# Edge loads of row tile 3 and edge biases of row tile 2 moved forward, three quarters of x moved back

### Which function is being tuned?

```
# x: (8, 2048, 256) f32, adj: (2048, 2048) int32
h1, h2, h3 = inp @ W1, inp @ W2, inp @ W3
e = leaky_relu(h1 @ h2.T, 0.2)
e = where(adj > 0, e, NEG_INF)
x1 = layernorm(x + relu(softmax(e) @ h3))          # layer 0
q = (x1 @ W).reshape(B, N, 4, 64)                  # layer 1: four heads
e = leaky_relu(q @ a_src (of the row) + q @ a_dst (of the column), 0.2)
attn = softmax(where(adj > 0, e, NEG_INF))
out = layernorm(x1 + elu(attn @ q))
```

### What does the change do?

In the program of SyncE only the first quarter of x is still loaded ahead of the first low turns; the second follows behind them, the third at the end of turn 0 and the fourth at the end of turn 2. The two loads of tile 3's edges stand one place further forward each (before the first low turn of tile 1, and between the two), and in turn 0 the load of turned edges goes behind the second low turn. On VectorE the bias (2, 0) is made ahead of `low_y`, and the bias (2, 1) where (2, 0) was made before. `load_edges(3, half)` waits for the bias (2, half).

```
--- before.py
+++ after.py
@@ -283,11 +283,11 @@
                 load_edges(1, half)
             sp.dma_start(w_in, W).then_inc(w_loaded, 16)
             sp.dma_start(a_rows.rearrange("p s d -> p (s d)"), a.partition_broadcast(P)).then_inc(w_loaded, 16)
-            for quarter in range(4):
-                load_x(quarter)
+            load_x(0)
             for half in range(2):
                 turn_low(0, half)
                 load_edges(2, half)
+            load_x(1)
             for t in range(NT - 1):
                 if t == S_PART_AT[0]:
                     store_s(0)
@@ -297,14 +297,18 @@
                 if 0 < t < NT - 3:
                     for half in range(2):
                         load_edges(t + 3, half)
+                if t == 0:
+                    load_edges(3, 0)
                 turn_low(t + 1, 0)
                 if t == 0:
-                    load_edges(3, 0)
-                if t < NT - 2:
+                    load_edges(3, 1)
+                elif t < NT - 2:
                     load_turned_edges(2 * t + 3)
                 turn_low(t + 1, 1)
                 if t == 0:
-                    load_edges(3, 1)
+                    load_turned_edges(3)
+                if t in (0, 2):
+                    load_x(2 + t // 2)
             load_turned_edges(2 * NT - 1)
             store_s(1)
             spread_s(1)
@@ -962,6 +966,8 @@
                     st.near_cut(dve, pair)
                 if t == 0:
                     extend_w(1)
+                if t == 0:
+                    make_bias(2, 0)
                 if makes_y(t) is not None:
                     low_y(makes_y(t))
                 split_high(t + 1, 0)
@@ -969,15 +975,13 @@
                     copy_norm()
                 split_low(t + 1, 0)
                 if t == 0:
-                    make_bias(2, 0)
+                    make_bias(2, 1)
                 if t == NT - 2:
                     invert(t)
                 split_high(t + 1, 1)
                 if t == 0:
                     scale_w()
                 split_low(t + 1, 1)
-                if t == 0:
-                    make_bias(2, 1)
             L = NT - 1
             dve.wait_ge(rowmax_full, NT)
             nc.vector.tensor_scalar(edgeless[:], st.rowmax[:], NO_EDGE / 2, None, ALU.is_le).then_inc(edgeless_full, 1)
```

### What did one profiled run look like?

How to read it: one execution, slowest core, us unless ns; L and a number is a source line. 1 busy time by engine, 2 the same in 40 slices (tenths; PEclk the granted TensorE clock), 3 DMA queues, 4 the chain that set the end, 5 groups by cost and what they waited for, 6 DMA issues and landing times.

```text
span 387.8 us, 14039 instructions; the slowest of 8 cores (382.2 to 387.8 us)
## 1 busy us (share of the span) xinstructions
PE 366.6 (95%) x6103; PEld 302.1 (78%) x6103; DVE 321.3 (83%) x641; ACT 309.5 (80%) x440; POOL 40.8 (11%) x59
## 2 busy tenths in 40 slices
PE   7999878999999999999999999899999899999992
PEld 6666554776678667766776678799999899999992
DVE  1669848788786996897889987899999999799785
ACT  2666674696679576877997887799999999998995
POOL 0300100010111010010101111102001001100021
PEclk9999999999999999999999999999999999999997
DMA  7989598689698796796987347136213402300005
GB/s 212 300 204 277 139 222 217 200 225 188 174 244 208 175 219 179 198 268 161 251 198 187 91 115 137 46 88 93 73 30 46 113 17 25 38 5 3 5 30 193
DMA packets 49016, 56.16 MB, mean 145 GB/s; under 512 B 35949, under 2 KB 38202, under 8 KB 48570
## 3 DMA queue, kind: packets, MB, share of 16 engines
q1 hardware_dynamic: 48378, 53.66, 53.6%
q0 software_dynamic: 576, 1.60, 4.0%
HBM read 43.12 MB, written 2.14 MB: 117 GB/s over the span
## 4 chain that ended last, share of the span: by engine, by line
PE 72%; DVE 6%; issue 4%; ACT 3%; DMA 3%; POOL 1%; SPq 1%; POOLq 0%; DVEq 0%
PE acc L1227 28%; PE e_ps L399 16%; PE out_ps L453 6%; PE out_ps L445 6%; PE out_ps L446 6%; PE pT_ps L431 3%; DMA adj_in<-adj 3%; PE x_ps L474 2%; PE y_ps L382 2%; PE x_ps L464 1%; PE acc L1231 1%; ACT probs L603 1%; ACT x_all L1360 1%; DVE probs L805 1%; PE pT_ps L358 1%
## 5 line engine op out<-in xcount | busy, mean ns | idle before, releaser
L1227 PE MATMUL acc<-v,masks 128*128 128x65 f16 x4096 | 129.2, 193 | 2.5 <-issue 1.3
L1227 PEld LDWEIGHTS acc<-v,masks 128*128 128x128 fp8e4 x4096 | 128.3, 97 | 3.6 <-issue 1.9
L1326 ACT ACTIVATE masks<-probs,d_huge 128x2048 fp8e4<-128x2048 f32 (+1 forms) x60 | 102.4, 1797 | 0.0
L445 PE MATMUL out_ps<-h_hi,pT_hi 128*128 128x257 f16 x256 | 59.8, 274 | 0.9 <-ACT gat L619 0.9
L446 PE MATMUL out_ps<-h_lo,pT_hi 128*128 128x256 f16 x256 | 59.5, 273 | 0.0
L399 PE MATMUL e_ps<-xT_hi,y_hi 128*128 128x512 f16 x128 | 48.8, 381 | 2.0 <-DVE bankmax L780 1.9
L399 PE MATMUL e_ps<-xT_lo,y_hi 128*128 128x512 f16 x128 | 48.7, 381 | 0.0
L399 PE MATMUL e_ps<-xT_hi,y_lo 128*128 128x512 f16 x128 | 48.7, 380 | 0.0
L611 ACT ACTIVATE pT_hi<-pT_ps 128x512 f16<-128x512 f16 x64 | 38.0, 594 | 7.3 <-PE pT_ps L431 7.1
L780 DVE CUSTOM_DVE_ANT_0 probs<-e_ps,edge_bias 128x512 f32<-128x512 f32 x64 | 43.4, 682 | 0.3 <-PE e_ps L399 0.2
L1456 DVE SCALAR_TENSOR_TENSOR masks<-masks,adjT 128x1024 int32<-128x1024 int32 (+1 forms) x40 | 40.2, 1006 | 2.5 <-ACT masks L1326 2.3
(11 more groups left out here) (156 smaller groups left out, 543.6 us busy)
## 6 DMA issues: line engine op xcount, KB each, us to landing
adj_in<-adj SPq DMA_DIRECT2D x32, 512.0 KB, 5.2
adjT_in<-adj_turned SPq DMA_DIRECT2D x32, 512.0 KB, 5.2
probs<-s_rows SPq DMA_DIRECT2D x24, 128.0 KB, 2.9
probs<-xT SPq DMA_DIRECT2D x4, 512.0 KB, 8.6
x_all<-x SPq DMA_DIRECT2D x4, 512.0 KB, 10.8
out<-x_all SPq DMA_DIRECT2D x16, 128.0 KB, 1.9
v<-values POOLq DMA_DIRECT2D x12, 130.0 KB, 3.3
q<-w SPq DMA_DIRECT2D x1, 512.0 KB, 5.1
```

Of the source, the lines that this page charges most:

```text
L445: nc.tensor.matmul(out_ps[:, 0:C + 1], w_hi, h3_hi[:, j, :], start=(j == 0), stop=False)
L1227: ins = nc.tensor.matmul(into, weights, v[:, h % 2, l, j, m], start=(first and unit == m == l == 0), stop=True, skip_group_check=True)
L1326: nc.scalar.activation(mask_bytes[:, slot(NT * h + j), 0, cols, j % 2], s_row, ACT.Relu, bias=d_huge[:, h, j:j + 1], scale=HUGE, saturate= ...
```

### How long did it take before?

| | before |
|---|---|
| time, median of 3 | 388.7 us (388.61 to 389.32) |
| the profiled execution | 389.68 us, span of its slowest core 387.8 us |
| spans of the cores | 382.2 to 387.8 us |
| PE busy | 366.6 us (95%) |
| DVE busy | 321.3 us (83%) |
| ACT busy | 309.5 us (80%) |
| issue to landing, half of a tile's edges | 5.2 us median, 32 loads |
| issue to landing, a quarter of x | 10.8 us median, 4 loads |
| low turn (DMA transpose) | on the same queue as the loads |

### Faster or slower?

The kernel now needs 1.0% less time.

| | before | after |
|---|---|---|
| time, median of 4 | 388.65 us (388.54 to 389.32) | 384.54 us (384.44 to 385.50) |
| ratio | 1 | 0.9896, 95% interval 0.987 to 0.9923 |
| spans of the cores, profiled execution | 382.2 to 387.8 us | 379.7 to 382.7 us |

The account below looks back on a forecast made before the run. It took one late transfer, the second half of tile 3's edges, to bind the kernel between 40 and 65 us. Gains of 0.6 + 1.8 + 0.85 = 3.3 us, less 0.3 us, gave 385.7 us, between 383.5 and 388.2.

Parts of the forecast that it names:

- this wait as the limit: VectorE, ahead of the bias (3, 1): waits 5.78 us for tile 3's second edge half; said to bind the kernel between 40 and 65 us.
- The earlier place in the program: SyncE, tile 3's two edge loads: issued about 4 us sooner, so the bias (3, 1) should find its data.
- 1.5 MB of x out of the way: SyncE's transfers: 1.5 MB of x no longer ahead of tile 3's edge loads, so the bias (3, 1) should find its data.
- the bias that goes into the wait for y_hi: VectorE, bias (2, 0) into a 0.90 us wait: TensorE's wait for a mask of tile 2 falls from 1.06 to about 0.45 us.
- the late low turn: TensorE, turned low half of P of tile 1: its 1.82 us wait should go, with fewer loads right ahead of the turn.
- the mask: TensorE, a mask of tile 3: its 0.85 us wait should go too, with VectorE on time.
- three waits of TensorE: TensorE, mask of tile 2, turned low half of tile 1, mask of tile 3: 0.6 + 1.8 + 0.85 = 3.3 us gained.
- 0.3 off for another core being the slowest: Whole kernel: 0.3 us taken off the 3.3 us gain, since the slowest core may be another.
- the lead would last to the end: From 77 us on: the chain is TensorE back to back, so the lead should last to the end.
- The way to the other side: Crowded queue of x quarters, turned edges and tile 4's edges: ScalarE or VectorE waits there, near 390.0 us; slower given 0.08.

### Why was the prediction right in direction and range, and somewhat low in size?

**The cause.** The main cause is the place of tile 3's two edge loads in SyncE's program, above all of the second. In the kernel before, the second half of row tile 3's edges was issued behind a load of turned edges and the second low turn of tile 1. It went out at 48.64 us, landed 10.39 us later, and VectorE stood still for 5.78 us ahead of its bias (2.68 to 5.92 us over the eight cores). Moved ahead of both it was issued at 44.00 us (3.4 us sooner, counted from the bias (1, 0)) and landed 6.0 us later, and no core waited for it. With only the two edge loads put back, the changed kernel took 0.996 of the time before, with an interval of 0.9914 to 1.0006 (387.1 us, so 2.6 of the 4.1 us lost, with 0.8 to 4.3 us in the interval), where the full change took 0.9896 (384.54 us), and VectorE waited 3.5 to 6.0 us again. In the kernel before, the stretch from the bias (1, 0), near 29.5 us, to the reciprocal that closes tile 2 was 40.83 us plus that wait on every core, to 0.04 us: nothing else in it varied.

**Two things came with the new place, and no run separates them.** The load was issued sooner, and it had less ahead of it on its way. An estimate from the rows of core 6: VectorE was ready for the bias at 53.28 us. Issued at 48.64 us and landed 6.0 us later, the load would have been 1.4 us late; issued 3.4 us sooner and landed 10.39 us later, 2.3 us late. By this estimate it took both to end the wait. How much of the way is owed to the turned edges and how much to the low turn ahead of it stays open.

**The forecast named this wait as the limit; right.** It rested on the chain of waits, where the load stood as one piece of 10.39 us, and not on the median of 5.2 us from issue to landing that all loads of edges showed.

**It gave two reasons why the load would come sooner; one was wrong.** The earlier place in the program was right. The other, 1.5 MB of x out of the way, was not: with x alone moved back the ratio was 0.9997 (0.9966 to 1.0028) and VectorE waited 3.1 to 6.3 us. The trace of the kernel before showed why: on core 6 the last quarter of x had landed by 36.0 us, 12.6 us before the late load was issued. What was still under way at 48.64 us was the load of the first half of tile 3's edges, one load of turned edges and the second low turn, which landed at 52.1, 55.5 and 57.9 us. The Trainium skill, "DMA: Bandwidth & Descriptors", section "Anatomy of one DMA — SWDGE (gpsimd) path", says that a wait on a semaphore is made by the sequencer that issues, before dispatch, and that the transfer engines only work off their queues; this trace agrees as far as SyncE goes, which issued nothing from 37.00 to 43.73 us, until the first low half of tile 1's P was made. For the second low turn that wait was only 0.26 us; issuing it took 2.26 us. What x behind the edges does give is cover for the biases of tile 2 in their new places: with x in front, VectorE waited 1.1 to 2.8 us for tile 2's edges on four of eight cores. The ratio of that kernel, 0.9886 (0.9846 to 0.9927), doesn't tell it from the full change.

**The forecast took 0.6 us for the bias that goes into the wait for y_hi; right.** TensorE's wait for the first mask of tile 2 fell from 1.06 to 0.45 us. Another run gives 0.61 us as well: with the edge loads of tile 3 put back and the bias still in front, the same stretch was 40.22 us plus the wait for the edges on every core, to 0.09 us, and not 40.83. Alone it shows nothing in the time: with only the biases moved the ratio was 0.9998 (0.9968 to 1.0027), and on six of eight cores VectorE then waited 0.27 to 2.81 us for the edges of tile 2.

**It added 1.8 us for the late low turn and 0.85 us for the mask; the sum held, the separate price of the turn didn't.** The turn's wait was covered by VectorE's. Three cores of the kernel before had no such wait, and their stretch was 40.83 us plus the wait for the edges like that of the others. With only the turned load moved behind the turn, the turn's wait was gone, the one for the mask doubled (on core 5 from 0.86 to 1.74 us), and the stretch followed VectorE's wait for the edges. The turn has a price only when the edges are in time: with the turned load back in front of the turn in the changed kernel, waits of 0.61 to 2.15 us on three cores lengthened the stretch by 0.8 to 2.3 us.

**The sum was too small by one term.** The forecast counted three waits of TensorE, 3.3 us, and took 0.3 off for another core being the slowest. A fourth went too: the 0.79 us that TensorE waited at 67.56 us for the normalised rows of tile 1, a job that VectorE does right behind the late masks. The four together fell by 0.61 + 1.82 + 0.85 + 0.79 = 4.07 us on core 6, where the stretch became 4.38 us shorter (46.64 to 42.26); 0.3 us are not assigned. VectorE's side of the same account: 0.60 us of its wait for y_hi and the 5.78 us for the edges gone, and 1.92 us back as waits for ScalarE (0.75 and 0.97) and TensorE (0.20), so 4.46 us. The allowance of 0.3 us for another core was not needed, because the change made the cores alike: seven of eight agree to 0.02 us in that stretch.

**It said that the lead would last to the end; right.** From the reciprocal of tile 2 to that of tile 15 core 6 took 162.42 us before and 162.14 us after, and to the end of the span 310.5 us in both.

**The way to the other side showed on one core.** On core 2 of the changed kernel ScalarE waited 1.42 us for turned edges, whose load was issued behind the third quarter of x and landed 11.39 us later:

```profile
60.33 1.06 ACT L583 ACTIVATE adjT<-adjT_in 128x1024 fp8e4<-128x1024 int32 x1 [1.42 <-DMA adjT_in<-adj_turned]
```

That core's stretch was 42.73 us in place of 42.27, and it was the slowest in the profiled execution: a cost of 0.5 us in that stretch, where the forecast's other side was 390.0 us.

### What carries over to other kernels?

When one engine issues all transfers in program order, the place of a load in that program settles two things: when it is issued, and what is on its way ahead of it. Look at both before blaming the traffic that was issued first: here that traffic (x) had landed 12.6 us before the late load was issued, and moving it gave nothing. An idle stretch of the transfer engines doesn't say that nothing was issued: on core 6 they moved nothing from 46 to 47 us with two loads out, and core 1 had no such stretch and waited for the edges all the same. Waits that one late job of an in-order engine causes downstream are not separate terms: find the one wait that all cores vary by (here the stretch was a constant plus that wait) and price the others from runs in which it is gone. A load that is moved forward needs its buffer free sooner, so the consumer of the buffer has to move with it.

### What did the runs show of the hardware that was not expected?

The time that SyncE spends on issuing a low turn isn't fixed: the second low turn of tile 1 took it 2.26 us in the kernel before and 2.66 us in the changed one, on core 6, where the loads of 512 KB in the same stretch took 0.43 to 0.69 us. On core 2 of the changed kernel it was 4.45 us for one turn, and of 1.24 us for another, and what stands behind a turn in the program waits that long:

```profile
55.07 4.45 SPq L258 DMA_TRANSPOSE pT_lo<-probs  x1
...
70.66 1.24 SPq L258 DMA_TRANSPOSE pT_lo<-probs  x1
```

No run here isolated what lengthens it.

Two loads of 512 KB that SyncE had issued by 46.08 us on core 6 of the kernel before landed at 52.1 and 55.5 us, and from 46 to 47 us, while SyncE was issuing a low turn, the transfer engines moved nothing at all. Why is not shown; core 1 had them at 0.99 of their time from 46 to 48 us.

The lower granted clock of the profiled execution of before was the other surprise. It was 0.81 in each microsecond from 19 to 23 us on core 6, which is neither full speed (2.4 GHz) nor the half of it (1.2 GHz). TensorE was busy without a gap from 15 to 24 us, in this execution as in that of after, which had 1.00 there; `y_lo` of the second block came 28.46 us behind that of the first, where after it was 27.57 us. In the same execution of before, cores 4, 5 and 7 had 28.46 to 28.47 us too, and cores 0 to 3 had 27.57 or 27.58 and a clock of 1.00 from 15 to 24 us. The lower clock came before the first loads that the change moves, those of x, which SyncE issues from 22.27 us on.
